# A row of negated maxima carried by SBUF transfers, in a fused attention and expert kernel on eight cores

## The chip, the cores and the metric

The kernel runs on the 8 cores of one Trainium2 chip (trn2), as one program with the same instructions on each core. The metric is device microseconds of the slowest core. Each core has the compute engines TensorE (PE), VectorE (DVE), ScalarE (ACT) and GpSimd (POOL), and SyncE (SP), whose queue issues nearly all transfers here.

## The reference

One block over x of shape (1, 2048, 128): a layer norm, then two branches on the normalised tokens, joined at the end.

```python
xn = layernorm(x)
# attention: 16 heads of 64, no scaling, a bias by bucketed relative position
q, k, v = heads(xn @ Wq), heads(xn @ Wk), heads(xn @ Wv)
attn = softmax(q @ k.T + bias(rel_bias_emb, key - query))
s = merge(attn @ v) @ Wo
# experts: 8 experts 128 -> 512 -> 128, the two largest logits of a token chosen
gates = softmax over the top 2 of (xn @ Wr + br), zero elsewhere
y = sum_e gates[:, e] * (relu(xn @ W1[e] + b1[e]) @ W2[e] + b2[e])
out = x + s * silu(y)
```

## The kernel before

**Tiling.** Each core owns 256 queries (two tiles of 128) and works on all 2048 keys. The key and query weights are folded into one matrix per head, so that a score is a product of the tokens themselves with `Qh`, the queries of a head. Heads go in 8 pairs: `Qh[:, g, :]` holds the 512 query columns of pair g, two heads of 256. Values and tokens are split into a high and a low part (`Qh`, `Ql`; `xTh`, `xTl`; `PH`, `PL`), so each product is three matmuls.

**Stages.** A setup normalises, builds the folded weights and runs the experts, in an order written out by hand for each engine (`TENSOR_ORDER`, `SCALAR_ORDER`, `VECTOR_ORDER`, `POOL_ORDER`, and `LOAD_ORDER` for SyncE's queue). Then a loop runs over 64 steps, 8 pairs of 8 steps; a step takes 256 keys. Each step has scores in two halves (L501 to L503, three matmuls of 512 columns each, into one of two score banks `ST`), exponentials on ScalarE (L669) and their high part (L678), the low part on GpSimd (L322), and, three steps later (`LAG`), the products with the values (L520 to L522). In the first three steps of a pair, the near steps, VectorE adds a position-dependent part of the bias to the scores ahead of the exponentials (L869).

**The maxima.** The exponentials need the maximum of each query's row. It comes in as a row of `Qh`: partition 0 of `Qh[:, g, :]` meets ones in the tokens, so that the score matmul subtracts the maximum by itself. The maxima of pair g+1 are found during pair g, in 16 chunks: a matmul of the high parts alone (L442) into one of the two banks `SM`, a bias on VectorE for six of the chunks (L824), and a reduction (L835). In `maxima` TensorE waits until the chunk two before is reduced:

```python
pe.wait_ge(mx_done, max(m - 1, NCHUNK))
```

`CHUNKS` says how many chunks each step of a pair takes (`FIRST_CHUNKS` for pair 0). TensorE's order within a step is: first half of the scores, a chunk, second half, a chunk, first half of the values, any further chunks, second half of the values. VectorE's order is the near correction, then the step's reductions. The chunks that carry a bias are 0, 1, 4 of the first head and 8, 9, 12 of the second.

**The row.** After the last chunk VectorE combines the maxima with the constant part of the bias (`combine`, L844 and L847) into `nm`, 128 partitions by 4. In the pair's last step TensorE turns the four columns of `nm` into a row of 512 in the bank `MV` (`turn`, L465), ahead of that step's value products, and VectorE copies the row into `Qh` (`row`, L852). The next pair's first score matmul waits for it (`row_ready`). For pair 0 the same stands in the setup as `turn.0` and `row.0`. On the queue of SyncE the tables of pair g+3 follow when the near steps of pair g are through. After step 4 and step 5 VectorE adds the previous pair's heads to the result (L888 to L893) out of a small output product (L534).

Of the kernel before, what the change touches and what calls it, by code (L numbers as in the profile page):

```python
# [18 lines left out]
P = 128  # L19
# [5 lines left out]
QT = NT // CORES  # L25
# [27 lines left out]
TR = 3  # L53
# [4 lines left out]

FIRST_CHUNKS = (0, 2, 2, 3, 3, 3, 3, 0)
CHUNKS = (1, 2, 2, 3, 3, 3, 2, 0)  # L60

# [6 lines left out]
def jobs(text):  # L68
# [18 lines left out]
SCALAR_ORDER = jobs(  # L87
# [8 lines left out]
POOL_ORDER = jobs(  # L96
# [3 lines left out]
    "x_own.0 k.0 diffs.0 q.0 w1.0 x.0 router.0 router_bias.0 x.1 w1.1 b1.0 w2.0 w1.2 w2.1 store.0 v.0 o.0 w1.3 "  # L100
    "tables.0 w1.4 tables.1 b2.0 w2.2 w2.3 far.0 w1.5 w1.6 tables.2 w2.4 w1.7 w2.5 w2.6 w2.7")

SHARES = [job for job in TENSOR_ORDER if job[0] in ("down", "bias2")]

SMALL = [job for job in TENSOR_ORDER if job[0] in ("u", "xq", "a", "q", "x", "b", "m", "gt", "turn")]

# [12 lines left out]
def build(nc, x, x_own_d, wqT, wkT, wvT, wo, emb, wr, br, w1, b1, w2, b2, diffs, far_rows, ident_c, out):  # L119
    vec = nc.dram_tensor("bias_by_distance", [H, VEC], F32, kind="Internal").ap()  # L120
    with ExitStack() as ctx:
# [40 lines left out]

        mx, mxb, nm = t_("mx", [P, 2, QT, STEPS]), t_("mxb", [P, 2, QT, STEPS]), t_("nm", [P, 2 * QT])
        PR = t_("PR", [P, RP, 2, 2, NQ])
# [32 lines left out]

        sm_ready, mx_done, nm_ready, mt_ready, row_ready = (s_(n) for n in ("sm_ready", "mx_done", "nm_ready", "mt_ready", "row_ready"))
        st_ready, near_done, exp_done, hi_done, lo_done, lo2_done, pv_done = (
# [3 lines left out]

        turn_bank = lambda g: MV if g else bank_of("turn", 0)
        out_bank = lambda g, t: SM[0] if (g, t) == (NPAIR - 1, QT - 1) else MV
# [10 lines left out]
        with nc.Block() as block:  # L216
            @block.sync
            def _(sp):
                def load_first_layer(e):

                    if e >= WR:
                        sp.wait_ge(w1_split, e - WR + 1)
                    sp.dma_start(W1[:, e % WR, :], w1[:, e, :]).then_inc(w1_in[e % WR], 16)

                def load_second_layer(e):

                    if e >= WR:
                        sp.wait_ge(y_ready, share("down", e - WR) + 1)
                    sp.dma_start(W2[:, e % WR, :, :], w2[:, e, :, :]).then_inc(w_in[e % WR], 16)

                def load_tables(p):

                    first = 2 * p * VEC
                    done = tab_in[p % TR]
                    sp.dma_start(tab[:, p % TR, :, :], bass.AP(tensor=vec.tensor, offset=first,
                                                               ap=[[1, P], [VEC, 2], [1, WIN]])).then_inc(done, 16)
                    for h in range(2):
                        sp.dma_start(edge[:, p % TR, h, :, :],
                                     bass.AP(tensor=vec.tensor, offset=first + h * VEC + OFF_NEXT,
                                             ap=[[1, P], [OFF_PREV - OFF_NEXT, 2], [1, NEAR]])).then_inc(done, 16)  # L240

                def load_tokens(i):
                    sp.dma_start(xe[:, i * NT // 2:(i + 1) * NT // 2, :],
                                 x[i * S // 2:(i + 1) * S // 2, :].rearrange("(t p) d -> p t d", p=P)).then_inc(rest_in[i], 16)

                def store_bias():

                    sp.wait_ge(u_saved, 2)
                    sp.dma_start(vec, u_s).then_inc(vec_out, 16)

                def load_first_tables(p):
                    if p == 0:
                        sp.wait_ge(vec_out, 16)
                    load_tables(p)

                loads = {"x_own": (x_own[:, :, :], x_own_d.rearrange("(t p) d -> p t d", p=P), own_in),
                         "diffs": (dif, diffs, bias_in), "k": (WK[:, :, :], wkT, k_in), "q": (WQ[:, :, :], wqT, q_in),
                         "v": (WV[:, :, :], wvT, vo_in), "o": (WO[:, :, :], wo, vo_in), "router": (wr_s[:, :], wr, route_in),
                         "router_bias": (br_s[:, :], br.partition_broadcast(P), br_in), "b1": (b1_s[:, :, :], b1, b1_in),
                         "b2": (b2_s[:, :], b2, b2_in),  # L260
                         "far": (far[:, :, :].rearrange("p s h -> p (s h)"), far_rows.partition_broadcast(P), far_in)}
                others = {"x": load_tokens, "w1": load_first_layer, "w2": load_second_layer, "tables": load_first_tables,
                          "store": lambda i: store_bias()}
                for kind, i in LOAD_ORDER:
                    if kind in loads:
                        place, source, done = loads[kind]
                        sp.dma_start(place, source).then_inc(done, 16)
                    else:
                        others[kind](i)
                for p in range(TR, NPAIR):  # L270

                    sp.wait_ge(near_done, (p - TR + 1) * NEAR_STEPS)
                    load_tables(p)
                sp.wait_ge(res_ready, 1)
                sp.dma_start(out.rearrange("(t p) d -> p t d", p=P), y[:, :, :]).then_inc(out_done, 16)
                sp.wait_ge(out_done, 16)
# [49 lines left out]
            def _(pe):  # L326
                def small_bank(job):

                    k = SMALL.index(job)
                    if k >= 3:  # L330
                        kind, i = SMALL[k - 3]
                        pe.wait_ge({"u": u_saved, "xq": xql_saved, "a": al_saved, "q": ql_saved, "x": xTl_saved, "b": b_saved,
                                    "m": mx_done, "gt": gT_saved, "turn": row_ready}[kind], i + 1)
                    return bank_of(*job)
# [123 lines left out]

                def turn(g):

                    pe.wait_ge(nm_ready, g + 1)
                    if g == 0:
                        small_bank(("turn", 0))
                    for j in range(2 * QT):
                        last = nc.tensor.transpose(turn_bank(g)[0:1, j * P:(j + 1) * P], nm[:, j:j + 1], ident[:, :])  # L465
                    last.then_inc(mt_ready, 1)

                def turn_gates():
# [6 lines left out]
                def second_bias():  # L475
# [4 lines left out]
                    for t in range(QT):  # L480
# [4 lines left out]
                         "route": lambda i: route(), "q": queries, "x": tokens, "up": up, "down": down, "m": first_maxima,  # L485
                         "gt": lambda i: turn_gates(), "bias2": lambda i: second_bias(), "turn": turn}
                for kind, i in TENSOR_ORDER:
# [55 lines left out]
                for n in range(NSTEP + LAG):  # L543
# [3 lines left out]
                    for i in range(2):  # L547
                        if n < NSTEP:
                            if s == 0 and i == 0:
                                pe.wait_ge(row_ready, g + 1)  # L550
                            scores(n, i)
                        for c in chunks[i:i + 1]:
                            maxima(g + 1, c)
                    if s == STEPS - 1 and g + 1 < NPAIR:
                        if g:
                            pe.wait_ge(o_read, 2 * g)
                        turn(g + 1)
                    for i in range(2):
# [125 lines left out]
            def _(dve):  # L684
# [164 lines left out]

                def row(g):  # L850
                    dve.wait_ge(mt_ready, g + 1)
                    nc.vector.tensor_copy(Qh[0:1, g, :], turn_bank(g)[0:1, :]).then_inc(row_ready, 1)  # L852

                setup = {"own": lambda i: own(), "xq": lambda i: low_own(), "a_low": low_a, "q_low": low_q, "x_low": low_x,
                         "stats": stats, "scale": lambda i: scale(), "norm": normalise, "shift": lambda i: shift(),
                         "compare": lambda i: compare(), "pick": lambda i: pick(), "sum": lambda e: add_share("down", e),
                         "sum_bias": lambda i: add_share("bias2", 0),
                         "m_max": lambda i: maxima(0, i, bank_of("m", i)), "combine": combine, "row": row}
                for kind, i in VECTOR_ORDER:
# [56 lines left out]
                for n in range(NSTEP):  # L916
                    g, s = divmod(n, STEPS)
                    if s < NEAR_STEPS:
                        near(n)
                    if s == STEPS - 1 and g + 1 < NPAIR:  # L920
                        row(g + 1)
                    if g + 1 < NPAIR:
                        for i in chunks_of(g, s):
                            maxima(g + 1, i, SM[i % 2])
                        if s == STEPS - 2:
                            combine(g + 1)
# [92 lines left out]
```

## Time and the profile before

| what | value |
|---|---|
| time, median of 3 runs | 297.66 us (297.14 to 298.28) |
| span of the profiled execution, slowest core (6) | 297.4 us |
| spans of the other cores | 290.7 to 294.9 us |
| TensorE matmul busy | 279.1 us, 94% of the span |
| VectorE busy | 185.4 us, 62% |
| ScalarE busy | 186.1 us, 63% |
| GpSimd busy | 172.4 us, 58% |
| share of the chain that ended last | TensorE 87%, transfers 6%, VectorE 2%, ScalarE 2% |

The profiled execution's own time is told by its span, 297.4 us from its first to its last instruction, and the last instruction waits for the store of the output; the median of the timed runs is 0.3 us above it. Engines overlap, so busy times don't add up to the span. A matmul's duration in the order of time contains the filling and draining of the array; the distance between starts is what a matmul takes of TensorE. "Idle before" names what ended an engine's wait.

### The profile page before, as it was taken

Reading aid. Unit: us, or ns where it says so; the run is one execution under the profiler, and the core shown is the slowest. Engines: PE = TensorE matmul, PEld = TensorE weight load, DVE = VectorE, ACT = ScalarE, POOL = GpSimd, SP = SyncE. Lnnn points to the kernel's source line nnn. Section 1 sums busy time; section 2 is a strip of 40 time slices with the busy share of each in tenths; the row PEclk is TensorE's granted clock in tenths of the full one; section 3 lists DMA queues with packets and bytes.
Section 4 is the critical chain, followed back from the end, with each engine's and each line's share of the span. In section 5 each row is a group of like instructions: output and inputs, shape, how many; then the busy total and the mean of one; then the engine's idle time right before and its main releaser. Section 6 shows DMA issues by size and latency. Waiting matters only on the chain.

```text
span 297.4 us, 4085 instructions; the slowest of 8 cores (290.7 to 297.4 us)
## 1 busy us (share of the span) xinstructions
PE 279.1 (94%) x1360; PEld 227.2 (76%) x1360; DVE 185.4 (62%) x449; ACT 186.1 (63%) x339; POOL 172.4 (58%) x143
## 2 busy tenths in 40 slices
PE   0898799999899999999999999999999999999992
PEld 0577698999677888788878887888888788877871
DVE  3385747756777567457846774675568366735673
ACT  1383336645687686667558766866675687669750
POOL 0414103431498596769667866967696767665430
PEclk9999669999999999999999999999999999999998
DMA  6968953110020020002001100300000000000000
GB/s 144 272 150 173 247 128 109 35 35 2 11 70 0 0 78 3 0 1 78 2 0 37 42 2 0 78 3 0 0 0 2 0 0 0 3 1 1 2 0 18
DMA packets 12917, 12.85 MB, mean 43 GB/s; under 512 B 5416, under 2 KB 10288, under 8 KB 12896
## 3 DMA queue, kind: packets, MB, share of 16 engines
q1 hardware_dynamic: 12704, 12.52, 16.6%
q8 instruction: 11, 0.18, 0.3%
q10 hardware_dynamic: 192, 0.07, 0.1%
q14 instruction: 10, 0.08, 0.1%
HBM read 12.38 MB, written 0.20 MB: 42 GB/s over the span
## 4 chain that ended last, share of the span: by engine, by line
PE 87%; DMA 6%; DVE 2%; ACT 2%; SPq 1%; issue 1%; POOL 0%; ACTq 0%
PE CT L520 10%; PE CT L521 10%; PE CT L522 10%; PE ST L501 10%; PE ST L503 10%; PE ST L502 10%; PE SM L442 9%; DMA W<-in_w 6%; PE CT L434 4%; PE MV L534 2%; PE ST L338 2%; PE ST L339 1%; PE ST L340 1%; PE MV L465 1%; PE SM L379 1%; PE MV L379 1%
## 5 line engine op out<-in xcount | busy, mean ns | idle before, releaser
L322 POOL TENSOR_TENSOR PL<-PR,PH 128x512 fp32r<-128x512 f32 x120 | 152.4, 1295 | 64.0 <-ACT PH L678 64.0
L669 ACT ACTIVATE PR<-ST,far 128x512 f32<-128x512 f32 x128 | 81.2, 687 | 64.8 <-PE ST L503 42.4
L835 DVE TENSOR_REDUCE mx<-SM 128x2 f32<-128x512 f32 x123 | 83.0, 688 | 14.6 <-PE SM L442 12.3
L678 ACT ACTIVATE PH<-PR 128x512 fp32r<-128x512 f32 x128 | 74.5, 632 | 0.0
L501 PE MATMUL ST<-Qh,xTh 128*128 128x512 f32 x128 | 52.0, 406 | 0.9 <-ACT PR L669 0.8
L520 PE MATMUL CT<-PH,xh 128*128 128x512 f32 x128 | 51.4, 401 | 0.0
L521 PE MATMUL CT<-PL,xh 128*128 128x512 f32 x128 | 50.8, 397 | 0.0
L502 PE MATMUL ST<-Ql,xTh 128*128 128x512 f32 x128 | 50.6, 395 | 0.0
L503 PE MATMUL ST<-Qh,xTl 128*128 128x512 f32 x128 | 50.6, 395 | 0.0
L522 PE MATMUL CT<-PH,xl 128*128 128x512 f32 x128 | 50.5, 395 | 0.0
L442 PE MATMUL SM<-xTh,Qh 128*128 128x512 f32 x123 | 48.7, 397 | 0.0
L501 PEld LDWEIGHTS ST<-Qh,xTh 128*128 128x128 f32 x128 | 24.1, 188 | 6.8 <-ACT PR L669 1.7
L520 PEld LDWEIGHTS CT<-PH,xh 128*128 128x128 f32 x128 | 24.0, 188 | 6.3 <-ACT ctx_s L652 0.4
L522 PEld LDWEIGHTS CT<-PH,xl 128*128 128x128 f32 x128 | 24.1, 188 | 5.8
L503 PEld LDWEIGHTS ST<-Qh,xTl 128*128 128x128 f32 x128 | 24.1, 188 | 5.7
L521 PEld LDWEIGHTS CT<-PL,xh 128*128 128x128 f32 x128 | 24.1, 188 | 5.2
L502 PEld LDWEIGHTS ST<-Ql,xTh 128*128 128x128 f32 x128 | 24.1, 188 | 5.1
L442 PEld LDWEIGHTS SM<-xTh,Qh 128*128 128x128 f32 x123 | 23.2, 189 | 5.9 <-DVE mx L835 0.4
L304 POOL TENSOR_TENSOR W1l<-W,W1h 128x512 fp32r<-128x512 f32 x8 | 10.1, 1271 | 27.5 <-ACT W1h L612 27.5
L869 DVE TENSOR_TENSOR ST<-ST,tab 128x512 f32<-128x512 f32 (+1 forms) x16 | 9.7, 655 | 17.1 <-PE ST L503 17.1
L824 DVE TENSOR_TENSOR SM<-SM,tab 128x218 f32<-128x218 f32 (+1 forms) x31 | 12.6, 407 | 8.3 <-PE SM L442 8.3
L623 ACT ACTIVATE hT<-ST,b_s 128x256 f32<-128x256 f32 x32 | 12.7, 475 | 8.1 <-PE CT L434 4.7
(137 smaller groups left out, 306.3 us busy)
## 6 DMA issues: line engine op xcount, KB each, us to landing
W<-in_w SPq DMA_DIRECT2D x16, 256.0 KB, 6.9
tab<-bias_by_distance SPq DMA_DIRECT2D x8, 384.0 KB, 3.2
edge<-bias_by_distance SPq DMA_DIRECT2D x16, 90.0 KB, 3.2
xe<-in_x SPq DMA_DIRECT2D x2, 512.0 KB, 8.7
WK<-in_wkT SPq DMA_DIRECT2D x1, 512.0 KB, 6.4
WQ<-in_wqT SPq DMA_DIRECT2D x1, 512.0 KB, 7.9
WV<-in_wvT SPq DMA_DIRECT2D x1, 512.0 KB, 5.2
WO<-in_wo SPq DMA_DIRECT2D x1, 512.0 KB, 6.8
```

Of the source, the lines that this page charges most:

```text
L322: nc.gpsimd.tensor_tensor(PL[:, n % RS, :, h, :], PR[:, n % RP, :, h, :], raw(PH[:, n % RS, :, h, :]), ALU.subtract).then_inc(lo_done, 1)
L442: nc.tensor.matmul(bank[:, :], Qh[:, g, q0:q0 + P], xTh[:, c * CH:(c + 1) * CH], start=True, stop=True).then_inc(sm_ready, 1)
L501: nc.tensor.matmul(bank, xTh[:, k], Qh[:, g, :], start=True, stop=False)
L502: nc.tensor.matmul(bank, xTh[:, k], Ql[:, g, :], start=False, stop=False)
L503: last = nc.tensor.matmul(bank, xTl[:, k], Qh[:, g, :], start=False, stop=True)
L520: nc.tensor.matmul(CT[:, :], xh[:, t, :], hi, start=t == 0, stop=False)
L521: nc.tensor.matmul(CT[:, :], xh[:, t, :], lo, start=False, stop=False)
L522: last = nc.tensor.matmul(CT[:, :], xl[:, t, :], hi, start=False, stop=t == NT - 1)
L623: nc.scalar.activation(hT[:, e % 2, j, :], ST[e % 2][:, j * NQ:(j + 1) * NQ], ACT.Relu, bias=b1_s[:, e, j:j + 1]).then_inc(h_ready, 1)
L669: nc.scalar.activation(PR[:, n % RP, :, h, :], src[:, :, h, :], ACT.Exp, bias=far[:, s, 2 * g + h:2 * g + h + 1]).then_inc(exp_done, 1)
L678: nc.scalar.activation(PH[:, n % RS, :, h, :], PR[:, n % RP, :, h, :], ACT.Copy).then_inc(hi_done, 1)
L835: nc.vector.reduce_max(mx[:, h, t, 2 * c:2 * c + 2], bank[:, :].rearrange("p (s k) -> p s k", s=2), AX).then_inc(mx_done, 1)
```

## The change

Three things change. The turn of the row on TensorE and the copy on VectorE go, in the loop and in the setup. In their place SyncE's queue issues four transfers per pair from one column of `nm` (128 partitions, 4 bytes each) to 128 neighbouring elements of partition 0 of `Qh`; the next pair's first score matmul waits for all four (`row_in`). In the setup `row.0` stands ahead of the load `w2.7`; in the loop the row of pair g+1 follows the tables of pair g+3. And the 16 chunks are spread over steps 0 to 5 (pair 0: 1 to 5) where they took steps 0 to 6 (pair 0: 1 to 6), and `combine` stands in step 5 where it stood in step 6.

```diff
-FIRST_CHUNKS = (0, 2, 2, 3, 3, 3, 3, 0)
-CHUNKS = (1, 2, 2, 3, 3, 3, 2, 0)
+FIRST_CHUNKS = (0, 3, 3, 4, 3, 3, 0, 0)
+CHUNKS = (2, 3, 3, 3, 3, 2, 0, 0)
...
-    "up.6 m.13 q.4 m.14 down.5 b.3 m.15 q.5 q.6 up.7 turn.0 down.6 q.7 down.7")
+    "up.6 m.13 q.4 m.14 down.5 b.3 m.15 q.5 q.6 up.7 down.6 q.7 down.7")
...
-    "m_max.12 sum.4 m_max.13 q_low.4 m_max.14 m_max.15 combine.0 q_low.5 sum.5 q_low.6 row.0 sum.6 q_low.7 sum.7")
+    "m_max.12 sum.4 m_max.13 q_low.4 m_max.14 m_max.15 combine.0 q_low.5 sum.5 q_low.6 sum.6 q_low.7 sum.7")
...
-    "tables.0 w1.4 tables.1 b2.0 w2.2 w2.3 far.0 w1.5 w1.6 tables.2 w2.4 w1.7 w2.5 w2.6 w2.7")
+    "tables.0 w1.4 tables.1 b2.0 w2.2 w2.3 far.0 w1.5 w1.6 tables.2 w2.4 w1.7 w2.5 w2.6 row.0 w2.7")
...
-        mx, mxb, nm = t_("mx", [P, 2, QT, STEPS]), t_("mxb", [P, 2, QT, STEPS]), t_("nm", [P, 2 * QT])
+        mx, mxb, nm = t_("mx", [P, 2, QT, STEPS]), t_("mxb", [P, 2, QT, STEPS]), t_("nm", [P, 2 * QT], F32R)
...
+                def load_row(g):
+
+                    sp.wait_ge(nm_ready, g + 1)
+                    for j in range(2 * QT):
+                        sp.dma_start(raw(Qh[0:1, g, j * P:(j + 1) * P]), raw(nm[:, j:j + 1])).then_inc(row_in, 16)
...
-                for p in range(TR, NPAIR):
-
-                    sp.wait_ge(near_done, (p - TR + 1) * NEAR_STEPS)
-                    load_tables(p)
+                for g in range(NPAIR - 1):
+
+                    if g + TR < NPAIR:
+                        sp.wait_ge(near_done, (g + 1) * NEAR_STEPS)
+                        load_tables(g + TR)
+                    load_row(g + 1)
...
-                def turn(g):
-
-                    pe.wait_ge(nm_ready, g + 1)
-                    if g == 0:
-                        small_bank(("turn", 0))
-                    for j in range(2 * QT):
-                        last = nc.tensor.transpose(turn_bank(g)[0:1, j * P:(j + 1) * P], nm[:, j:j + 1], ident[:, :])
-                    last.then_inc(mt_ready, 1)
...
-                                pe.wait_ge(row_ready, g + 1)
+                                pe.wait_ge(row_in, 2 * QT * 16 * (g + 1))
...
-                    if s == STEPS - 1 and g + 1 < NPAIR:
-                        if g:
-                            pe.wait_ge(o_read, 2 * g)
-                        turn(g + 1)
...
-                def row(g):
-                    dve.wait_ge(mt_ready, g + 1)
-                    nc.vector.tensor_copy(Qh[0:1, g, :], turn_bank(g)[0:1, :]).then_inc(row_ready, 1)
...
-                    if s == STEPS - 1 and g + 1 < NPAIR:
-                        row(g + 1)
...
-                        if s == STEPS - 2:
+                        if s == STEPS - 3:
                             combine(g + 1)
```

## Rows read from the trace of the kernel before

**Rows 1.** Stretches: length, busy PE, PEld, DVE, ACT, POOL, clock, DMA share, GB/s

```profile
73.70:98.08 24.38, 23.18 (x102) 17.60 (x101) 17.76 (x34) 17.95 (x32) 17.88 (x15) 1.00 0.10 25
...
152.95:180.40 27.45, 27.45 (x126) 22.18 (x125) 17.59 (x38) 18.82 (x34) 20.29 (x16) 1.00 0.08 22
```

**Rows 2.** TensorE in order of time, first score matmuls of steps 0 to 2

```profile
152.95 0.40 PE L501 MATMUL ST<-Qh,xTh 128*128 128x512 f32 x1
...
154.36 0.39 PE L503 MATMUL ST<-Qh,xTl 128*128 128x512 f32 x1
...
155.99 0.40 PE L501 MATMUL ST<-Qh,xTh 128*128 128x512 f32 x1
...
160.65 0.40 PE L503 MATMUL ST<-Qh,xTl 128*128 128x512 f32 x1
```

**Rows 3.** VectorE in order of time, near steps of the same pair

```profile
154.79 1.22 DVE L869 TENSOR_TENSOR ST<-ST,tab 128x512 f32<-128x512 f32 x2 [2.36 <-PE ST L503]
155.91 0.42 DVE L824 TENSOR_TENSOR SM<-SM,tab 128x256 f32<-128x256 f32 x1
156.37 0.69 DVE L835 TENSOR_REDUCE mx<-SM 128x2 f32<-128x512 f32 x1
...
158.08 0.25 DVE L824 TENSOR_TENSOR SM<-SM,edge 128x90 f32<-128x90 f32 x1
...
161.09 0.35 DVE L869 TENSOR_TENSOR ST<-ST,edge 128x180 f32<-128x180 f32 x1 [1.44 <-PE ST L503]
161.35 0.68 DVE L835 TENSOR_REDUCE mx<-SM 128x2 f32<-128x512 f32 x1
```

**Rows 4.** All engines in order of time, a bank wait in pair 0

```profile
80.21 1.28 DVE L835 TENSOR_REDUCE mx<-SM 128x2 f32<-128x512 f32 x2
...
80.95 0.19 PEld L442 LDWEIGHTS SM<-xTh,Qh 128*128 128x128 f32 x1 [0.20 <-DVE mx L835]
...
81.28 0.39 PE L501 MATMUL ST<-Qh,xTh 128*128 128x512 f32 x1
```

**Rows 5.** TensorE in order of time, the turn of the next pair's row

```profile
178.56 0.60 PE L465 MATMUL MV<-ident,nm 128*1 128x128 f32 x4
...
179.23 0.39 PE L521 MATMUL CT<-PL,xh 128*128 128x512 f32 x1
```

**Rows 6.** Transfers: issues by line, SyncE's queue in time, the second-layer and first-layer loads

```profile
edge<-bias_by_distance SPq DMA_DIRECT2D x16, 90.0 KB, 3.2
...
bias_by_distance<-PR SPq DMA_DIRECT2D x1, 64.0 KB, 1.9
...
80.75 0.98 SPq L238 DMA_DIRECT2D edge<-bias_by_distance  x2
...
DMA to landing us min/median/max: 2.7/6.9/13.5
```

**Rows 7.** VectorE in order of time, the pair's last steps

```profile
170.14 0.17 DVE L888 RECIPROCAL rz<-MV 128x2 f32<-128x2 f32 x1 [0.34 <-PE MV L534]
...
171.15 0.69 DVE L835 TENSOR_REDUCE mx<-SM 128x2 f32<-128x512 f32 x1
...
175.94 0.69 DVE L835 TENSOR_REDUCE mx<-SM 128x2 f32<-128x512 f32 x1 [0.17 <-PE SM L442]
...
176.99 0.19 DVE L847 TENSOR_REDUCE nm<-mxb 128x4 f32<-128x32 f32 x1
```

**Rows 8.** VectorE, then TensorE, in order of time, end of the setup

```profile
67.22 0.19 DVE L847 TENSOR_REDUCE nm<-mxb 128x4 f32<-128x32 f32 x1
...
71.90 2.05 PE L434 MATMUL CT<-W,hT 128*128 128x128 f32 x16
```

**Rows 9.** VectorE in order of time, pair 0

```profile
77.73 0.69 DVE L835 TENSOR_REDUCE mx<-SM 128x2 f32<-128x512 f32 x1
...
94.56 1.40 DVE L844 TENSOR_TENSOR mxb<-mx,far 128x16 f32<-128x16 f32 x2
```

More of the change, by code:

```diff
@@ L100 @@
     "x_own.0 k.0 diffs.0 q.0 w1.0 x.0 router.0 router_bias.0 x.1 w1.1 b1.0 w2.0 w1.2 w2.1 store.0 v.0 o.0 w1.3 "
-    "tables.0 w1.4 tables.1 b2.0 w2.2 w2.3 far.0 w1.5 w1.6 tables.2 w2.4 w1.7 w2.5 w2.6 w2.7")
+    "tables.0 w1.4 tables.1 b2.0 w2.2 w2.3 far.0 w1.5 w1.6 tables.2 w2.4 w1.7 w2.5 w2.6 row.0 w2.7")
 SHARES = [job for job in TENSOR_ORDER if job[0] in ("down", "bias2")]
-SMALL = [job for job in TENSOR_ORDER if job[0] in ("u", "xq", "a", "q", "x", "b", "m", "gt", "turn")]
+SMALL = [job for job in TENSOR_ORDER if job[0] in ("u", "xq", "a", "q", "x", "b", "m", "gt")]
 def chunks_of(g, s):
@@ L196, in build @@
         gT_ready, gT_saved, ey_ready = s_("gT_ready"), s_("gT_saved"), s_("ey_ready")
-        sm_ready, mx_done, nm_ready, mt_ready, row_ready = (s_(n) for n in ("sm_ready", "mx_done", "nm_ready", "mt_ready", "row_ready"))
+        sm_ready, mx_done, nm_ready, row_in = (s_(n) for n in ("sm_ready", "mx_done", "nm_ready", "row_in"))
         st_ready, near_done, exp_done, hi_done, lo_done, lo2_done, pv_done = (
@@ L201, in build @@
         ctx_saved, o_ready, o_read, res_ready = (s_(n) for n in ("ctx_saved", "o_ready", "o_read", "res_ready"))
-        turn_bank = lambda g: MV if g else bank_of("turn", 0)
         out_bank = lambda g, t: SM[0] if (g, t) == (NPAIR - 1, QT - 1) else MV
@@ L262, in _ @@
                 others = {"x": load_tokens, "w1": load_first_layer, "w2": load_second_layer, "tables": load_first_tables,
-                          "store": lambda i: store_bias()}
+                          "store": lambda i: store_bias(), "row": load_row}
                 for kind, i in LOAD_ORDER:
@@ L332, in small_bank @@
                         pe.wait_ge({"u": u_saved, "xq": xql_saved, "a": al_saved, "q": ql_saved, "x": xTl_saved, "b": b_saved,
-                                    "m": mx_done, "gt": gT_saved, "turn": row_ready}[kind], i + 1)
+                                    "m": mx_done, "gt": gT_saved}[kind], i + 1)
                     return bank_of(*job)
@@ L485, in _ @@
                          "route": lambda i: route(), "q": queries, "x": tokens, "up": up, "down": down, "m": first_maxima,
-                         "gt": lambda i: turn_gates(), "bias2": lambda i: second_bias(), "turn": turn}
+                         "gt": lambda i: turn_gates(), "bias2": lambda i: second_bias()}
                 for kind, i in TENSOR_ORDER:
@@ L857, in _ @@
                          "sum_bias": lambda i: add_share("bias2", 0),
-                         "m_max": lambda i: maxima(0, i, bank_of("m", i)), "combine": combine, "row": row}
+                         "m_max": lambda i: maxima(0, i, bank_of("m", i)), "combine": combine}
                 for kind, i in VECTOR_ORDER:
```

## The prediction

> **What bounds the kernel now.** I read four views in this order. The first is busy time by stretch, cut where a pair's first score matmul starts. In the stretch of a middle pair TensorE is busy from end to end, 27.45 of 27.45 us, at the full granted clock, while VectorE is busy 17.59; pair 0 is the exception, 23.18 of 24.38 [rows 1]. So from pair 1 to pair 6 a microsecond that TensorE gains or loses is a microsecond of the end. The second view is TensorE's order of time over one pair. Thirteen matmuls, from the first of step 0 to the first of step 1, take 155.99 - 152.95 = 3.04 us, 0.234 each; their durations of 0.39 overlap and must not be summed [rows 2]. The third is VectorE's order of time over the same steps. What to see there is that in the near steps (0, 1 and 2 of a pair) VectorE does nothing for the maxima until it has corrected the scores of that step, and these are complete only after the second half of the scores [rows 3]. The fourth is the few places where TensorE did wait for a maxima bank, for the price of such a wait [rows 4].
>
> **The transposes go.** A turn starts at 178.56; the matmul after the next starts at 179.23. Without it that matmul would start 0.234 after 178.56, so a turn costs 0.67 - 0.23 = 0.44 us of TensorE [rows 5]. There are seven in the loop and one in the setup: a gain of 0.44 for each of pairs 1 to 6. The copies of the row on VectorE go too; VectorE is not full, so I give nothing for them.
>
> **The maxima are packed.** This is the part that decides. A chunk of maxima is one matmul into one of two banks, and the matmul of chunk m waits until chunk m-2 is reduced. Pairs 1 to 6 had 1, 2, 2, 3, 3, 3, 2 chunks in steps 0 to 6; now 2, 3, 3, 3, 3, 2. The number of matmuls is the same. But near steps 1 and 2, which had two chunks, now have three, and step 0 has two. I lay out the pair from its first score matmul at 0.
>
> Step 0. Scores, chunk 0 and second scores are 7 matmuls, to 1.64. The correction starts at 154.79 - 152.95 = 1.84, chunk 0's bias at 155.91, its reduction at 156.37 and lasts 0.69: done at 157.06 - 152.95 = 4.11 [rows 2, 3]. Chunk 1 stands behind it on VectorE with its own bias, 0.28 from its start to the reduction's, and a reduction of 0.69 [rows 3], done by 5.0. Step 0 on TensorE now has 14 matmuls; chunk 2 of step 1 comes after three more, at 17 x 0.234 = 3.98, and finds its bank free only at 4.11.
>
> What a late bank costs is read in pair 0: a first reduction of 0.69 from 80.21 ends at 80.90, the weight load of the waiting matmul starts at 80.95, and the matmul behind it at 81.28 [rows 4]. So the next matmul starts 0.05 + 0.33 after the reduction's end. For chunk 2 that is 4.11 + 0.38 = 4.49, where without a wait it would be 18 x 0.234 = 4.21: 0.28 lost.
>
> Steps 1 and 2. Call E the end of the second scores (the start of its last matmul plus 0.23). Near step 2 shows the last score matmul at 160.65, the correction at 161.09, the reduction of the step's first chunk at 161.35 [rows 2, 3]: the correction starts at E + 0.21, that reduction at E + 0.47 and it is done at E + 1.16. TensorE meanwhile does the second chunk and three value matmuls and wants the third chunk at E + 4 x 0.234 = E + 0.94. The third chunk needs the bank of the first. The matmul after it starts at E + 1.16 + 0.38 = E + 1.54 instead of E + 1.17: 0.37 lost, in step 1 and again in step 2. Steps 3 to 5 have no correction, and three chunks in such a step run today without a wait.
>
> Sum of a middle pair: 0.28 + 0.37 + 0.37 - 0.44 = +0.58 us, six times, +3.5. If the refilling of TensorE (0.10 of each wait, 0.33 - 0.23) were hidden, the three would be 0.72 and the sum +0.28 a pair, +1.7: the lower bound. The wait in the trace pays it, so I keep 0.58. Steps 6 and 7 shrink to 12 matmuls, 2.8 us; ScalarE and GpSimd are busy 18.82 and 20.29 in a pair of eight steps, 2.4 and 2.5 a step [rows 1], and still fit.
>
> **The transfers.** Each row is four transfers of 128 pieces of 4 bytes, issued by the queue of SyncE. Nothing in the trace is this small and scattered, so I bound it. Two edge tables issue in 0.98, 0.49 each [rows 6]; the fourth issue begins 1.5 after the maxima at the latest. From issue to landing a store of 64 KB takes 1.9 and an edge table of 256 pieces 3.2 [rows 6]. I take 2.5, between them: landed 0.05 + 1.47 + 2.5 = 4.0 after the maxima, bounds 3.4 to 4.7. What covers it: in a middle pair the last chunk's reduction starts when VectorE has first summed the previous pair's heads (170.14 to 171.15, 1.0 us, in step 4), and the row of maxima is out 176.99 + 0.19 - 175.94 = 1.24 after that start [rows 7]. With two chunks in step 5 behind those heads this falls about at the start of step 6, some 22.1 from the pair's start, and the next pair's scores want the row at 28.0. 5.9 us of cover against 4.0: hidden, and if the cover were gone each pair would pay the difference. On the queue only the tables of pair g+3 stand ahead of the row; they wait for step 2's correction and are out long before step 5.
>
> A rule speaks against this part. The Trainium skill (DMA: Bandwidth & Descriptors, Rules for kernel authors) says that a transpose in flight should not be a plain transfer with a rearranged pattern, which it puts at a 19-fold difference. An estimate by it, 19 times the 1.9 us of the row above, is 36 us, longer than a pair, and would add 30 us to each of seven; no run here shows it, and the nearest row, 256 pieces in 3.2 us, does not point to it.
>
> **Setup.** Row 0 stands on the queue ahead of the last load of the second layer. That load's slot had long been free; now it waits for the maxima, ready at 67.22 + 0.19 = 67.41 [rows 8], and four issues, so its issue begins at about 69.3. The quickest load of its kind landed 2.7 after issue [rows 6]: 72.0. Its user, the last product of the experts, started at 71.90 [rows 8], and without turn 0 would start 0.44 earlier. After it the scores start at once. So this costs 0.1 at best, 0.9 if it lands like an edge table behind the four; I take 0.3.
>
> **Pair 0.** It lasted 24.38 [rows 1]: 94 matmuls (no values in steps 0 to 2) are 21.98, the turn 0.44, waits 1.96. It now has 0, 3, 3, 4, 3, 3 chunks, and in steps 1 and 2 no value matmuls stand before the third. In step 1 it waits for chunk 0, whose reduction starts at 77.73 [rows 9], done 78.42, so step 2 starts at 78.80, where 15 matmuls and a refill would end at 73.70 + 3.6 = 77.3: 1.5 lost. In step 2 the next matmul starts at E + 1.54 instead of E + 0.47: 1.07. The first of step 3's four waits again, 0.25. Waits 2.8, no turn: 24.8, +0.4; with rounding I take +0.5. Here the combining of the maxima once took 1.40 [rows 9], where in the middle pair 0.36 lie between the last reduction's end and the row's start [rows 7]; if it does so again row 1 lands about when it is wanted, up to 1.0 late.
>
> **The sum.** 3.5 + 0.3 + 0.5 = +4.3 us. The profiled execution has a span of 297.4, which begins with the first load and ends with the last store, and the median of the runs is 297.66; the runs lie between 297.14 and 298.28, so I add to the median: 302.0.
>
> **The rivals.** A, the forecast, chance 0.78. Its own range goes from 1.7 + 0.1 + 0 = +1.8 to 3.5 + 0.9 + 1.5 = +5.9: 299.5 to 303.6.
> B, the other side, 0.11: the bank waits don't come, since VectorE gets to the first chunk of a near step earlier than the rows say. It decides in steps 1 and 2, if the reduction is done by E + 0.79 (0.38 before E + 1.17) instead of E + 1.16; the break-even of the whole is where the three waits together are 0.31 instead of 1.02, since 6 x (0.31 - 0.44) + 0.8 is nothing. With none of them and none in pair 0: -0.44 x 6 - 0.9 + 0.3 = -3.2, 294.4. For it speaks only VectorE's idle third; against it the program order and [rows 3, 4].
> C, 0.06: waits half as long, 0.51 against 0.44, +0.4 over six pairs and some +0.5 outside: 298.6.
> D, 0.05: the transfers land late. At 6.9 from issue, the median of loads that crowd each other [rows 6], the row lands 8.4 after the maxima, 2.5 late in seven pairs, on top of A: about 319. Against it: the transfer engines are 8 to 10 per cent busy in those stretches [rows 1]. The page's 19-fold would be D at its worst; its chance is within the 0.05.
> That the change would not do what it says cannot be: the transposes are gone from the program.
>
> **Numbers.** Predicted 302.0, range 298.0 to 304.6, which takes in C and a late row 1, and leaves out B and D. A measurement of this kernel can tell about 0.5 per cent, 1.5 us. Slower than that: 0.82 (A but for its lowest edge, and D); within it 0.07 (C and that edge); faster 0.11 (B).
>
> **What would show it.** After the change a middle pair lasts about 28.0 instead of 27.45; TensorE shows waits for the reductions ahead of the maxima matmuls, some 1 us a pair, at the first chunk of step 1 and the third of steps 1 and 2; no wait for the row, whose transfers land about 2 us before the next pair; the last product of the setup waits for its weights by some tenths. It is wrong if a middle pair lasts 27.0 (B), or if the first score matmul of a pair waits for a transfer (D).

## The result, and the profile after

The changed kernel takes 303.7 us (median of 4 runs, 303.26 to 304.6); the kernel before takes 297.4 in the same comparison. The ratio is 1.0229, with a 95% interval of 1.0209 to 1.0249: slower by 2.3%, or 6.3 us. The forecast was 302.0, range 298.0 to 304.6, slower by 4.3. The direction and the main cause held; one term, the setup, was several times larger than I gave it.

The spans of the two profiled executions don't show the difference (301.5 against 297.4 on core 6): the part of the setup ahead of the change differs from execution to execution, so I compare lengths between fixed points. The ranges are over the eight cores.

| between | before | after | difference | forecast |
|---|---|---|---|---|
| row of maxima of pair 0 ready, first scores | 6.30 | 7.5 to 8.4, on core 6 10.6 | +1.2 to +2.1, on core 6 +4.3 | +0.3 |
| pair 0, first scores to pair 1's | 24.4 or 25.5 | 25.1 or 26.3 | +0.7 to +0.8 | +0.5 |
| a middle pair (each of pairs 1 to 6) | 27.43 | 28.11 | +0.68 | +0.58 |

Six times 0.68 is 4.1; with 0.75 and 1.2 to 2.1 that is 6.1 to 6.9, and 6.3 was measured.

The stretches of pair 0 and of one middle pair after, on core 6 (columns as in [rows 1]):

```profile
71.85:98.18 26.33, 23.04 (x97) 17.21 (x96) 18.09 (x33) 18.23 (x32) 18.37 (x15) 1.00 0.11 23
...
154.42:182.52 28.10, 27.78 (x122) 21.64 (x121) 16.80 (x37) 19.04 (x35) 20.35 (x17) 1.00 0.10 22
```

The middle pair of [rows 1] was busy from end to end; here 0.32 us of TensorE are empty even by the row that counts overlapping durations. Where they lie shows in TensorE's order of time, steps 1 and 2 of pair 2 after, which answers to [rows 2]:

```profile
130.04 0.39 PE L501 MATMUL ST<-Qh,xTl 128*128 128x512 f32 x1
130.55 0.50 PE L449 MATMUL SM<-xTh,Qh 128*128 128x512 f32 x1
130.88 0.39 PE L499 MATMUL ST<-Qh,xTh 128*128 128x512 f32 x1
...
132.28 0.39 PE L520 MATMUL CT<-PH,xl 128*128 128x512 f32 x1
132.78 0.50 PE L449 MATMUL SM<-xTh,Qh 128*128 128x512 f32 x1
133.12 0.39 PE L518 MATMUL CT<-PH,xh 128*128 128x512 f32 x1
...
136.14 0.39 PE L520 MATMUL CT<-PH,xl 128*128 128x512 f32 x1
136.64 0.50 PE L449 MATMUL SM<-xTh,Qh 128*128 128x512 f32 x1
136.98 0.39 PE L518 MATMUL CT<-PH,xh 128*128 128x512 f32 x1
```

From the matmul before a chunk to the one behind it two spacings, 0.47, would pass. Here it is 0.84, 0.84 and 0.84: 0.37 lost three times. These are the three places named ahead: the first chunk of step 1 and the third chunks of steps 1 and 2. Each of the three chunk matmuls also lasts 0.50 where its neighbours last 0.39. The score matmul at 98.18 further down, which waited 1.21 for a transfer, also lasts 0.50: here it is the mark of a matmul that found TensorE empty.

VectorE's order of time over the same steps, which answers to [rows 3]:

```profile
128.22 1.22 DVE L859 TENSOR_TENSOR ST<-ST,tab 128x512 f32<-128x512 f32 x2 [6.36 <-PE ST L501]
...
129.80 0.69 DVE L829 TENSOR_REDUCE mx<-SM 128x2 f32<-128x512 f32 x1
...
131.79 0.35 DVE L859 TENSOR_TENSOR ST<-ST,edge 128x180 f32<-128x180 f32 x1 [0.40 <-PE ST L501]
132.05 1.28 DVE L829 TENSOR_REDUCE mx<-SM 128x2 f32<-128x512 f32 x2
...
135.64 0.35 DVE L859 TENSOR_TENSOR ST<-ST,edge 128x180 f32<-128x180 f32 x1 [1.05 <-PE ST L501]
```

The reduction that TensorE waits for at 132.78 starts at 132.05, right behind the correction, and ends 0.69 later, at 132.74. In the brackets VectorE itself had been idle, 0.40 and 1.05, waiting for the scores to correct. It stood idle with a finished chunk behind the instruction that it waited on.

The transfers in the order of time of SyncE's queue, and then in the list of issues by line (number, size of each, us from issue to landing), answer to [rows 6]:

```profile
61.24 3.01 SPq L245 DMA_DIRECT2D Qh<-nm  x4
64.29 0.59 SPq L228 DMA_DIRECT2D W<-in_w  x1
...
94.26 2.41 SPq L245 DMA_DIRECT2D Qh<-nm  x4
...
148.42 2.41 SPq L245 DMA_DIRECT2D Qh<-nm  x4
```

```profile
Qh<-nm SPq DMA_DIRECT2D x32, 0.5 KB, 2.0
```

Four issues take 2.41, 0.60 each, and 3.01 in the setup. Each lands 2.0 (the median) after its issue began. In the middle pair the last lands about 148.42 + 1.8 + 2.0 = 152.2, and the next pair's scores start at 154.42: hidden, with 2.2 to spare. Ahead of pair 6 the four took 3.60 on this core, and that pair didn't wait either.

The setup and the start of pair 1 in TensorE's order of time, and then VectorE's row of pair 0 with GpSimd's over the same time, answer to [rows 8] and [rows 9]:

```profile
68.47 3.62 PE L441 MATMUL CT<-W,hT 128*128 128x128 f32 x16 [3.15 <-issue]
71.85 0.48 PE L499 MATMUL ST<-Qh,xTh 128*128 128x512 f32 x1
...
98.18 0.50 PE L499 MATMUL ST<-Qh,xTh 128*128 128x512 f32 x1 [1.21 <-DMA Qh<-nm]
```

```profile
91.44 2.57 DVE L838 TENSOR_TENSOR mxb<-mx,far 128x16 f32<-128x16 f32 x2
```

```profile
91.41 2.56 POOL L329 TENSOR_TENSOR PL<-PR,PH 128x512 fp32r<-128x512 f32 x2 [0.96 <-ACT PH L672]
```

The last product of the experts now stands 3.15 us still, and pair 1 waits 1.21 for its row, since the combining took 2.57 in pair 0, as long as two instructions of GpSimd that began 0.03 before it. On core 6 the standing still had a second price. Its stretches there (columns as in [rows 1]) show the granted clock:

```profile
65.00:68.40 3.40, 0.32 (x3) 0.12 (x2) 0.97 (x3) 0.60 (x1) 0.60 (x1) 1.00 0.34 77
68.40:72.00 3.60, 3.53 (x17) 3.56 (x18) 0.00 (x0) 0.00 (x0) 0.00 (x0) 0.53 0.00 0
```

After the wait TensorE was granted little more than half its clock, 1.2 GHz for nearly all of the product, which took 3.62 instead of the 2.05 of [rows 8].

### The profile page after: what moved, and what is told of

Same layout as the page of the kernel before. It is cut to its first block, busy times and chain, and to the rows that moved or that the text cites. A ratio compares the mean times of both kernels' runs of the same rounds, so it can differ in the third digit from the quotient of the medians.

```text
span 301.5 us, 4038 instructions; the slowest of 8 cores (296.7 to 301.5 us)
## 1 busy us (share of the span) xinstructions
PE 277.0 (92%) x1328; PEld 220.4 (73%) x1328; DVE 182.6 (61%) x441; ACT 186.9 (62%) x339; POOL 172.5 (57%) x143
## 4 chain that ended last, share of the span: by engine, by line
PE 78%; DVE 10%; DMA 6%; issue 3%; ACT 1%; SPq 1%; ACTq 0%; DVEq 0%
PE SM L449 10%; PE ST L501 9%; PE ST L499 9%; PE ST L500 9%; PE CT L518 8%; PE CT L519 8%; PE CT L520 8%; PE CT L441 5%; DVE mx L829 4%; DMA W<-in_w 3%; DVE ST L859 3%; DMA ident<-in_ident 3%; PE MV L532 2%; PE ST L345 1%; PE ST L347 1%
## 5 line engine op out<-in xcount | busy, mean ns | idle before, releaser
L449 PE MATMUL SM<-xTh,Qh 128*128 128x512 f32 x123 | 50.8, 416 | 3.9 <-DVE mx L829 2.1
L441 PE MATMUL CT<-W,hT 128*128 128x128 f32 x128 | 18.5, 305 | 3.1 <-issue 3.1
L441 PEld LDWEIGHTS CT<-W,hT 128*128 128x128 f32 x128 | 17.9, 221 | 3.9 <-issue 3.3
```

The source lines that it names most:

```text
L441: last = nc.tensor.matmul(CT[:, t * D:(t + 1) * D], hT[:, e % 2, j, t * P:(t + 1) * P], W2[:, e % WR, j, :], start=j == 0, stop=j == NJ - 1)
L449: nc.tensor.matmul(bank[:, :], Qh[:, g, q0:q0 + P], xTh[:, c * CH:(c + 1) * CH], start=True, stop=True).then_inc(sm_ready, 1)
```

## The experiments

Lengths between the same points as above, in us; the ratio is to the kernel before.

| kernel | ratio (95% interval) | maxima to scores | pair 0 | middle pair |
|---|---|---|---|---|
| changed kernel | 1.0229 (1.0209 to 1.0249) | 7.5 to 10.6 | 25.1 or 26.3 | 28.11 |
| e1, spread alone | 1.0225 (1.0201 to 1.0250) | 6.3 | 25.4 | 28.47 |
| e2, transfers alone | 1.0398 (1.0364 to 1.0431) | 7.6 to 8.8 | 26.3 to 28.6 | 28.23 |
| e3, load ahead of row | 1.0173 (1.0149 to 1.0196) | 5.9 | 25.1 or 26.3 | 28.11 |
| e4, chunk ahead of correction | 1.0029 (1.0004 to 1.0053) | 7.5 to 9.5 | 23.9 to 26.2 | 27.00 |
| e6, both | 0.9891 (0.9848 to 0.9935) | 5.9 | 23.9 or 25.1 | 27.00 |
| e7, both, pair 0 spread anew | 0.9903 (0.9873 to 0.9933) | 5.9 | 25.0 | 27.00 |

**e1: the spread alone**, in the kernel before.

```diff
-FIRST_CHUNKS = (0, 2, 2, 3, 3, 3, 3, 0)
-CHUNKS = (1, 2, 2, 3, 3, 3, 2, 0)
+FIRST_CHUNKS = (0, 3, 3, 4, 3, 3, 0, 0)
+CHUNKS = (2, 3, 3, 3, 3, 2, 0, 0)
...
-                        if s == STEPS - 2:
+                        if s == STEPS - 3:
                             combine(g + 1)
```

> The kernel before with only the new spread of the chunks (and the combining in step 5); the transposes and the copies on VectorE stay, no SBUF transfers. Theory A (a middle pair is longer because chunks 2, 4 and 7 wait for their bank behind the near corrections, three times 0.37 us): a middle pair takes 27.43 + 1.11 = 28.54 us, pair 0 gains some 1 us, and the time is about 297.4 + 6.7 + 1 = 305, slower than the changed kernel. Theory B (the transfers slow the pair: they come late or disturb other traffic in SBUF, and the spread costs nothing): a middle pair stays at 27.43 and the time at 297.4.

Measured: 303.23 against 296.74, and a middle pair of 28.47. The time, which I put at about 305 and above the changed kernel's, came out level with it. Theory B falls: with no transfer of a row in the program a middle pair is 1.04 longer. Between 100 and 260 us, in pairs 1 to 6, the list of waits (us in total, times, longest) has the weight load (PEld) ahead of a chunk waiting three times a pair, as in the changed kernel:

```profile
PEld SM L442 <- DVE mx L835: 9.3, 18, 0.5
```

A middle pair is 0.07 less than the 28.54 expected, and VectorE's order of time in this kernel shows where:

```profile
123.02 0.68 DVE L852 CAST Qh<-MV 1x512 fp32r<-1x512 f32 x1 [3.76 <-PE MV L465]
125.99 1.22 DVE L869 TENSOR_TENSOR ST<-ST,tab 128x512 f32<-128x512 f32 x2 [2.29 <-PE ST L503]
```

The correction of step 0 starts 0.43 after the last score matmul starts (at 125.56) here, and 0.50 after it (127.72 to 128.22) in the changed kernel. Here VectorE had copied a row and then been idle for 2.29; there it had been idle for 6.36. Neither the copy nor the idle time explains the 0.07: in e2, where no row is copied either and VectorE is idle for 5.8, it is 0.43 again. Its cause stays open.

**e2: the transfers alone**, in the changed kernel.

```diff
-FIRST_CHUNKS = (0, 3, 3, 4, 3, 3, 0, 0)
-CHUNKS = (2, 3, 3, 3, 3, 2, 0, 0)
+FIRST_CHUNKS = (0, 2, 2, 3, 3, 3, 3, 0)
+CHUNKS = (1, 2, 2, 3, 3, 3, 2, 0)
...
-                        if s == STEPS - 3:
+                        if s == STEPS - 2:
                             combine(g + 1)
```

> The changed kernel with the old spread of the chunks and the combining back in step 6: the transfers alone. The row of maxima is ready 24.2 us after the pair's start and the next scores are wanted at 27.43 - 0.44 = 26.99. Theory A (four issues of 0.60 and a landing of 2.0, which are hidden only where there is cover): the row lands 0.05 + 1.8 + 2.0 = 3.9 after the maxima, at 28.1, so TensorE waits 1.1 for a transfer once a pair and a middle pair takes 28.1 to 28.2, without a wait for a bank; the time is about that of the changed kernel, 303. Theory B (the transfers disturb other work): a middle pair takes clearly more than 28.2. If the transfers were short enough to hide in 2.8 us, a middle pair would take 27.0 and the time would be about 296.

Measured: 308.51. The middle pairs (2 to 5) came out at 28.23, as theory A has it, each with a wait of about 1 us for a transfer. The total was 5.5 us above what I wrote, and the trace says where the rest is. The list of waits on core 4 (us in total, times, longest):

```profile
PE ST L499 <- DMA Qh<-nm: 10.9, 7, 4.0
```

The wait ahead of pair 1 is 2.7 to 4.0 long, since the slow combining of pair 0 is exposed as well. On five of the eight cores the clock fell with it. TensorE's order of time on core 0, from that wait on:

```profile
99.01 0.50 PE L499 MATMUL ST<-Qh,xTh 128*128 128x512 f32 x1 [2.79 <-DMA Qh<-nm]
...
99.89 0.63 PE L449 MATMUL SM<-xTh,Qh 128*128 128x512 f32 x1
100.31 0.63 PE L499 MATMUL ST<-Qh,xTh 128*128 128x512 f32 x1
100.74 0.63 PE L500 MATMUL ST<-Ql,xTh 128*128 128x512 f32 x1
...
103.22 0.40 PE L519 MATMUL CT<-PL,xh 128*128 128x512 f32 x1
103.46 0.39 PE L520 MATMUL CT<-PH,xl 128*128 128x512 f32 x1
```

The spacing is 0.43 for some 3 us and then 0.23 again. Pair 1 takes 29.76 there, and 29.6 to 30.9 on the five, against 28.2 on the cores whose clock held. Before pair 7 the four issues took 3.57 in place of 2.41 on SyncE's queue (core 4), which was exposed too; the changed kernel hid an issue as long ahead of its pair 6:

```profile
266.59 3.57 SPq L245 DMA_DIRECT2D Qh<-nm  x4
```

So the transfers do need the earlier end of the maxima. Without it they cost more than the transposes did.

**e3: the load ahead of row 0**, in the changed kernel.

```diff
-    "... tables.2 w2.4 w1.7 w2.5 w2.6 row.0 w2.7")
+    "... tables.2 w2.4 w1.7 w2.5 w2.6 w2.7 row.0")
```

> The changed kernel with the last second-layer load back ahead of row 0 on the queue of SyncE; nothing else differs. Theory A (in the setup that load waits behind the row's maxima and four issues): from the maxima of pair 0 to the first scores it takes 6.28 - 0.44 = 5.8 us instead of 7.5 to 8.4 (10.6 on the core whose clock fell); row 0 lands by 5.3 and is not waited for; the time falls by 1.7 to 2.6 us to about 301.5. Rival (row 0 itself is what the first scores wait for): no change, and a wait for a transfer at the first score matmul. Middle pairs 28.11 in both.

Measured: 301.73, and 5.94 us from the maxima to the first scores on every core; no core's clock fell there. The queue of SyncE on core 5, with the load now long before the row:

```profile
55.37 0.33 SPq L228 DMA_DIRECT2D W<-in_w  x1
64.03 2.42 SPq L245 DMA_DIRECT2D Qh<-nm  x4
```

The first scores didn't wait for row 0. The setup's loss was the load behind the row: without it the length is within 0.1 of what the kernel before would have without its turn, 6.30 - 0.44 = 5.86.

**e4: the first chunk ahead of the correction**, in the changed kernel. VectorE's instructions are the same, in another order.

```diff
+                    ahead = 1 if s < NEAR_STEPS else 0
+                    for i in chunks_of(g, s)[:ahead]:
+                        maxima(g + 1, i, SM[i % 2])
                     if s < NEAR_STEPS:
                         near(n)
                     if g + 1 < NPAIR:
-                        for i in chunks_of(g, s):
+                        for i in chunks_of(g, s)[ahead:]:
                             maxima(g + 1, i, SM[i % 2])
```

> The changed kernel with one change of VectorE's order: in steps 0, 1 and 2 the step's first chunk is reduced ahead of the near correction, not behind it. The same instructions, transfers and chunks per step. Theory A (the third chunk waits for the first one's reduction, which stands behind the correction): the first chunk is reduced 1.12 after its matmul starts, the third is wanted 1.87 after, so the waits go: a middle pair takes 26.99, pair 0 about 24, and the time falls by 6 x 1.12 + 1 = 7.7 to about 296. Theory B (transfers): a middle pair stays at 28.11. Rival C (VectorE has too much to do in these steps, whatever the order): the correction comes late instead, ScalarE and then TensorE wait for it, and a middle pair stays above 27.6.

Measured: a middle pair of 27.00, where A said 26.99, B 28.11 and C over 27.6. VectorE's order of time in a middle pair:

```profile
127.11 0.43 DVE L818 TENSOR_TENSOR SM<-SM,tab 128x256 f32<-128x256 f32 x1 [5.65 <-PE SM L449]
127.58 0.69 DVE L829 TENSOR_REDUCE mx<-SM 128x2 f32<-128x512 f32 x1
128.19 1.21 DVE L859 TENSOR_TENSOR ST<-ST,tab 128x512 f32<-128x512 f32 x2
...
133.83 0.69 DVE L829 TENSOR_REDUCE mx<-SM 128x2 f32<-128x512 f32 x1 [0.37 <-PE SM L449]
134.52 0.35 DVE L859 TENSOR_TENSOR ST<-ST,edge 128x180 f32<-128x180 f32 x1
134.78 0.68 DVE L829 TENSOR_REDUCE mx<-SM 128x2 f32<-128x512 f32 x1
```

In step 2 the reduction fits into the time in which VectorE had stood waiting for the scores; the correction starts 0.44 after the last score matmul starts (at 134.08), as it did before. In step 0 it does come later, 0.87 after that matmul (at 127.32) and not 0.50, as C had it, but TensorE doesn't wait for it. The 18 waits of the weight load that e1 has between 100 and 260 us are gone from this kernel's list. What is left of TensorE's own waits for the banks, both in pair 0:

```profile
PE SM L449 <- DVE mx L829: 0.8, 2, 0.5
```

The total, 297.6 against 296.74, is 1.6 above what I wrote. The setup's loss is still in it, with the clock fallen on two of the eight cores (9.3 and 9.5 from the maxima to the scores); that this is the 1.6 is argued, and e6, without that loss, bears it out.

**e6: both**, the diffs of e3 and e4 together.

> Both cures in one kernel: the first chunk of steps 0, 1 and 2 reduced ahead of the near correction, and the last second-layer load ahead of row 0. Theory A (the loss of the change is the sum of the bank waits and the queue in the setup, and both can be had back): from the maxima of pair 0 to the first scores 5.9 us (6.28 before the change), pair 0 24 to 25.3, a middle pair 27.0 (27.43 before): 0.3 + 0.4 + 2.6 = 3.3 less than before the change, a ratio of about 0.989. Rival (something else of the transfers costs time, since the kernel with the new order alone was measured at 1.003 of before, where these terms would give 0.997): the ratio stays at 0.996 or above.

Measured: 294.01 against 297.45, 0.9891, the 0.989 that the terms gave. The interval ends at 0.9935, below the rival's 0.996, so nothing else of the transfers costs an amount that shows. One stretch of a middle pair (columns as in [rows 1]) and the one wait for a row that is left, ahead of pair 1 on four of the cores:

```profile
151.40:178.40 27.00, 27.00 (x122) 21.92 (x120) 17.01 (x37) 18.82 (x35) 20.31 (x17) 1.00 0.09 22
```

```profile
PE ST L499 <- DMA Qh<-nm: 1.2, 1, 1.2
```

TensorE is busy from end to end again, as in [rows 1], and a pair is 0.43 shorter than the 27.43 before: the transposes. This kernel is shorter than both the kernel before and the changed one, by 1.1% and, by the ratios of the table, some 3%.

**e7: pair 0 spread anew**, on top of e6.

```diff
-FIRST_CHUNKS = (0, 3, 3, 4, 3, 3, 0, 0)
+FIRST_CHUNKS = (0, 3, 4, 4, 3, 2, 0, 0)
```

> The same kernel with pair 0's chunks as 0, 3, 4, 4, 3, 2 in place of 0, 3, 3, 4, 3, 3, so that the last one stands second in step 5, not third. Theory A (the first score matmul of pair 1 waits 1.2 us for row 1 where the combining in pair 0 takes 2.57 us, and the maxima come 0.9 earlier now): that wait shrinks to 0.3 or nothing on those cores, at the price of a fourth chunk in step 2; 0 to 0.9 less than the kernel without it. Rival (the fourth chunk of step 2 waits for its bank as long as the row did): no difference.

Measured: 294.45, a ratio of 0.9903 whose interval covers that of e6. No core waits for row 1 any more, but each waits longer for a bank in pair 0:

```profile
PE SM L449 <- DVE mx L829: 1.9, 3, 1.0
```

Pair 0 takes 25.0 on all cores, where e6 has 23.9 on four and 25.1 on four. The rival holds: the fourth chunk of step 2 costs about what the row did. The combining, which took 1.40 or 2.57 in pair 0 of every other kernel, takes 0.28 to 0.29 on all eight cores here. VectorE's order of time and GpSimd's, on core 1:

```profile
92.61 0.28 DVE L838 TENSOR_TENSOR mxb<-mx,far 128x16 f32<-128x16 f32 x2
```

```profile
90.02 2.53 POOL L329 TENSOR_TENSOR PL<-PR,PH 128x512 fp32r<-128x512 f32 x2 [1.45 <-ACT PH L672]
```

GpSimd had ended at 92.55, 0.06 before it.

## Why the prediction was right, and where it was not

- **The transposes, 0.44 a pair.** Right: once the bank waits are gone (e4, e6) a middle pair is 27.43 - 27.00 = 0.43 shorter.
- **The bank waits, 0.28 + 0.37 + 0.37.** Right in place and mechanism: e1 has them without a transfer, e4 loses them by order alone. The two of the third chunks measured 0.37. The first was mis-sized: 0.37, since the correction of step 0 starts 0.07 later than [rows 2, 3] gave, for a reason that stays open (e1). Middle pair +0.68 instead of +0.58.
- **The transfers hidden in a middle pair.** Right: no wait, landed 3.9 after the maxima where I took 4.0. That the sum came out is luck: an issue took 0.60, not 0.49, and a landing 2.0, not 2.5, and the two errors nearly cancel. E2 shows the price when the cover is gone, 28.23 - 27.00 = 1.23 a middle pair. The estimate of 36 us by the 19-fold rule of the Trainium skill (DMA: Bandwidth & Descriptors, Rules for kernel authors) is far off for these: 128 pieces of 4 bytes landed in 2.0 us, about what the store of 64 KB in [rows 6] took. The rule's own comparison is with the hardware's transposing transfer, which no run here uses. The same page of the Trainium skill (Issuing engines are not separate DMA queues) has the time to initiate a transfer as usually small against the transfer; here it was 0.60 of the 2.0 us from issue to landing, and four in a row, 2.41, were the larger part of the 3.9, so the measurement decides.
- **The setup, "I take 0.3", with 0.9 as its upper end.** This step failed in size: +1.2 to +2.1 on seven cores and +4.3 on core 6. The mechanism was the one named, and e3 takes it away by one move in the queue. The load's issue began 2.6 to 3.5 after the maxima on the eight cores and not 1.9, since the four issues ahead of it took up to 3.4, and it landed 2.9 to 3.1 after that on seven cores, not 2.7. On core 6 the issue began 3.08 after the maxima and the product that needs the load started 4.2 after that issue. I priced a quiet queue, and I had not thought of the clock falling while TensorE stood.
- **Pair 0, +0.5.** Measured +0.7 to +0.8, on cores with the same length of combining. The late row 1, which I kept as an upper end, came: 1.2 on the cores whose combining took 2.57. In the kernel before that combining had cost a wait as well, so most of it cancels.
- **The sum**, 4.3 against 6.3: of the 2.0 missing, 0.9 to 1.8 is the setup, 0.6 the middle pairs and 0.2 to 0.3 pair 0. The measured 303.7 lies just above the 303.6 at which A's own range ended. The rest of the stated range was meant for a late row 1; that the setup's miss fell into it is luck.

Why the first combining in the loop takes 1.40 or 2.57 can be read from the traces. Of the 1024 instructions of the combining on all cores of the eight kernels (the kernel before, the changed one and the six experiments), 80 took about 1.3 us and the others 0.17 to 0.19. All 80 stand in pair 0; each began at most 0.03 after an instruction of GpSimd's low part, of 1.28, and ended 0.04 to 0.05 after it. In e7 no such instruction was running, and the combining was short on all cores. So VectorE waits out GpSimd there. That this is the cause is read from 80 of 80 cases and e7; no run was made for it. The second of the two instructions begins at most 0.02 after GpSimd's next one in all 56 cases outside e7, and waits for it in 24 (2.57) and not in 32 (1.40); no row tells them apart.

## What to carry to other kernels

When TensorE is full, an instruction order on another engine is worth as much as its load. VectorE was idle for a third of the time, and still each pair lost 1.1 us, because a finished chunk stood behind an instruction that waited for later work. Before you pack work more densely between two buffers, write out when each buffer is freed in the consumer's own order; if the freeing instruction stands behind a wait, move it ahead. And a small transfer put on a queue is paid for by whatever stands behind it there, in issues, before it has moved a byte.

## What the runs showed of the hardware that was not expected

- A transfer of 128 pieces of 4 bytes from one column of SBUF into one row takes 0.60 us to issue and lands 2.0 after its issue began; single issues in the changed kernel took up to 1.8.
- TensorE's granted clock fell to its lower level after waits of 1.9 us (e2, core 7, ahead of pair 7) to 4.0 us, on some cores and not on others with a wait of much the same length (in e2 ahead of pair 1 core 0 waited 2.79 and lost it, core 6 waited 2.80 and kept it). While it was low a matmul of 512 columns took 0.43 and not 0.23. In pair 1 of e2 this cost 1.4 to 2.7 us more than the wait.
- VectorE's correction in step 0 started 0.50 after the start of the matmul that it waited for in the changed kernel and in e3, after 6.4 us of idle time, and 0.43 or 0.44 in the kernel before, in e1 and in e2, after 2.3 to 5.9 us. In e4 another instruction started 0.49 after its matmul (127.11 and 126.62), after 5.65 us, so the idle time alone does not order them.
- An instruction of VectorE with two operands in SBUF, 128 by 16 and 0.18 us long, took 1.3 us in 80 cases, in each of which it began at most 0.03 behind an instruction of GpSimd and ended 0.04 to 0.05 after it; in 32 cases it began at most 0.01 behind one and did not wait.
